# A perceiver kernel: the order of the opening transfers, and keys ahead of queries

## The diff under test

The queue's order becomes: two context tiles, w_k, six context tiles, w_v, w_q. TensorE transposes five context tiles and the bias rows, then computes a key tile of batch 0 (its eight products with w_k's high part first, then the four with the low part), context tile 5, the other key tile of batch 0, context tiles 6 and 7, x, the key tiles of batch 1, and the value tiles with the queries behind the first and their transposes behind the second. Five matmuls on context data between tile 5 and x (`keep_clock(5)`) are gone. ScalarE and VectorE follow that order; VectorE's statistics of x move from behind context tile 2 to behind tile 4 and the copy of the rows.

```diff
@@ bank_plan @@
-    order = [("ctx", t) for t in range(6)] + [("x", 0), ("ctx", 6), ("ctx", 7), ("Q", 0, 0), ("rows",)]
-    order += [("K", 0, 0, 0), ("QT", 0, 0)] + [("K", 0, 0, i) for i in range(1, 4)]
-    order += [("V", 0, 0, i) for i in range(4)]
+    order = [("ctx", t) for t in range(5)] + [("rows",), ("K", 0, 0, 0), ("ctx", 5), ("K", 0, 0, 2), ("ctx", 6)]
+    order += [("ctx", 7), ("x", 0), ("K", 0, 0, 1), ("K", 0, 0, 3), ("V", 0, 0, 0), ("Q", 0, 0)]
+    order += [("V", 0, 0, 1), ("QT", 0, 0), ("V", 0, 0, 2), ("V", 0, 0, 3)]
@@ SyncE @@
             for t, d in enumerate(d_ctx):
                 r = (t % 4) * P
                 sp.dma_start(ctx_in[:, t, :], ctx_4096[t // 4, r:r + P, :]).then_inc(d, 16)
-            load_kv((0, 0), "k")
+                if t == 1:
+                    load_kv((0, 0), "k")
+            load_kv((0, 0), "v")
             for k, d in enumerate(d_wq0):
                 sp.dma_start(wq_sb[:, k, :], WQ[0][k * P:(k + 1) * P, 0:8 * HD]).then_inc(d, 16)
-            load_kv((0, 0), "v")
@@ TensorE @@
             def turn_norm(layer):
                 for name in fills.get(f"x{layer}", []):
                     general(name)
-                if layer == 0:
-                    pe.wait_ge(ctx_hi_done, S // P)
-                    keep_clock(5)
-                elif layer == 4:
+                if layer == 4:
                     keep_clock(14)
                 pe.wait_ge(xn_done, layer + 1)
                 turn_x(("x", layer))
...
             def keys0(p, i):
                 j, b = i // 2, i % 2
+                stationary = lambda n, k: (wk_hi, wk_lo)[n][:, k, j * HD:(j + 1) * HD]
+                moving = lambda n, k: ctx_of(n, k, slice(b * S, (b + 1) * S))
+                if p == 0 and i < 2:
+                    for t in range(4 * b, 4 * b + 4):
+                        emptied(pe, ("ctx", t))
+                if p == 0 and i == 0:
+
+                    pe.wait_ge(hi_done, 1)
+                    a = take(("K", 0, p, i))
+                    for k in range(KT):
+                        for n in range(2):
+                            pe.matmul(a[:, :], stationary(0, k), moving(n, k), start=(k == 0 and n == 0), stop=False)
+                    split_ready(0, p, 0)
+                    for k in range(KT):
+                        mm = pe.matmul(a[:, :], stationary(1, k), moving(0, k), start=False, stop=(k == KT - 1))
+                    mm.then_inc(a_full, 1)
+                    return
                 if i == 0:
                     split_ready(0, p, 0)
-                if p == 0 and i == 0:
-                    emptied(pe, ("ctx", 6))
-                    emptied(pe, ("ctx", 7))
                 a = take(("K", 0, p, i))
-                thrice(a[:, :], lambda n, k: (wk_hi, wk_lo)[n][:, k, j * HD:(j + 1) * HD],
-                       lambda n, k: ctx_of(n, k, slice(b * S, (b + 1) * S))).then_inc(a_full, 1)
+                thrice(a[:, :], stationary, moving).then_inc(a_full, 1)
...
-            for t in range(6):
+            for t in range(5):
                 ctx_tile(t)
-            turn_norm(0)
-            for t in range(6, 8):
-                ctx_tile(t)
-            queries(0, 0)
             pe.wait_ge(d_rows, 128)
             a = take(("rows",))
             pe.transpose(a[:, 0:50], rows[0:50, :], ident[0:50, 0:50]).then_inc(a_full, 1)
             keys0(0, 0)
+            ctx_tile(5)
+            keys0(0, 2)
+            ctx_tile(6)
+            ctx_tile(7)
+            turn_norm(0)
+            keys0(0, 1)
+            keys0(0, 3)
+            by_token(("V", 0, 0, 0), (wv_hi, wv_lo), 1)
+            queries(0, 0)
+            by_token(("V", 0, 0, 1), (wv_hi, wv_lo), 1)
             turn_queries(0, 0)
-            for i in range(1, 4):
-                keys0(0, i)
-            for i in range(4):
+            for i in (2, 3):
                 by_token(("V", 0, 0, i), (wv_hi, wv_lo), 1)
@@ ScalarE @@
-            for t in range(8):
+            def context_hi(t):
                 full(act, ("ctx", t))
                 act.activation(ctx_hi[:, :, t * P:(t + 1) * P], bank(("ctx", t))[:, :]
                                .rearrange("p (k n) -> p k n", k=KT), ACT.Copy).then_inc(ctx_hi_done, 1)
+
+            context_hi(0)
+            context_hi(1)
             split_hi(0, 0, "K")
+            for t in range(2, 5):
+                context_hi(t)
+            general(("K", 0, 0, 0))
+            context_hi(5)
+            general(("K", 0, 0, 2))
+            context_hi(6)
+            context_hi(7)
+            split_hi(0, 0, "V")
+            general(("K", 0, 0, 1))
+            general(("K", 0, 0, 3))
             general(("Q", 0, 0))
-            split_hi(0, 0, "V")
-            for i in range(4):
-                general(("K", 0, 0, i))
@@ VectorE @@
-            for t in range(8):
+            def context_lo(t):
                 name = ("ctx", t)
                 dve.wait_ge(ctx_hi_done, t + 1)
                 full(dve, name)
                 c = slice(t * P, (t + 1) * P)
                 dve.tensor_tensor(ctx_lo[:, :, c], bank(name)[:, :].rearrange("p (k n) -> p k n", k=KT),
                                   ctx_hi[:, :, c].bitcast(F32), ALU.subtract).then_inc(empties(name), 1)
-                if t == 2:
-                    dve.wait_ge(d_x, 16)
-                    stats()
-                elif t == 4:
-                    normalise(0)
-                elif t == 5:
-                    turned_x(0)
+
+            for t in range(5):
+                context_lo(t)
             copy(("rows",), colw[:, 0:50], bank(("rows",))[:, 0:50])
+            dve.wait_ge(d_x, 16)
+            stats()
+            context_lo(5)
+            normalise(0)
+            context_lo(6)
+            context_lo(7)
+            turned_x(0)
             emptied(dve, ("rows",))
             link(dve.tensor_scalar(bqs[:, :], colw[:, 0:NH], SCALE, None, ALU.mult))
             link(dve.scalar_tensor_tensor(out=qkw[:, :], in0=colw[:, 48:49], scalar=SCALE, in1=colw[:, 49:50],
                                           op0=ALU.mult, op1=ALU.mult))
+            for i in range(2):
+                general(("V", 0, 0, i))
             general(("QT", 0, 0))
-            for i in range(4):
+            for i in range(2, 4):
                 general(("V", 0, 0, i))
```

## The program it belongs to

```
x = x + L0_xattn(layernorm(x), ctx_4096, Wq, bq, Wkv, bkv, Wo, bo)
    q = query @ Wq + bq                      # 32 heads of 128
    k, v = split(kv @ Wkv + bkv)             # 8 key/value heads of 128
    attn = softmax(q k^T / sqrt(128)); o = attn v; return o @ Wo + bo
x = x + L0_attn(layernorm(x), w_gate, w_up, w_down)   # and four more sublayers
```

## The kernel as it stood

| | before |
|---|---|
| time, median of 3 runs | 477.71 us (476.9 to 478.22) |
| profiled execution | 476.19 us, span 474.4 us |
| TensorE (PE) busy | 439.1 us, 93% |
| VectorE (DVE) busy | 215.3 us, 45% |
| ScalarE (ACT) busy | 173.2 us, 37% |
| GpSimd (POOL) busy | 77.9 us, 16% |
| PE busy, 0 to 5 us, 10 to 12 us, 20 to 25 us | 1.14, 1.22, 5.00 us |
| DMA, 5 to 10 us, 10 to 12 us | 366, 404 GB/s |

### Its profile

The page is one execution under the profiler, slowest core; times in us unless marked ns, Lnnn a source line. Parts: engine busy times, 40 slices in busy tenths (PEclk is TensorE's granted clock), DMA queues, the critical chain, the costliest instruction groups (busy, mean ns, idle before and its releaser), DMA issues.

```text
span 474.4 us, 7454 instructions
## 1 busy us (share of the span) xinstructions
PE 439.1 (93%) x2851; PEld 329.0 (69%) x2851; DVE 215.3 (45%) x564; ACT 173.2 (37%) x515; POOL 77.9 (16%) x89
## 2 busy tenths in 40 slices
PE   5999999999999979999999199999999999999984
PEld 4596796797589566599998046585766866675552
DVE  4213233134132543399999821332535235543555
ACT  4322322232231541547666103337445245441020
POOL 4421021003002100114413201121322013000001
PEclk9999999999999999999999679999999999999997
DMA  8961500920480498031522501991676140040000
GB/s 297 370 240 59 208 1 8 358 80 0 153 291 1 149 346 247 4 93 58 202 68 83 183 1 53 328 373 42 226 263 236 36 171 8 1 178 1 0 1 11
DMA packets 40819, 64.38 MB, mean 136 GB/s; under 512 B 3950, under 2 KB 21518, under 8 KB 40784
## 3 DMA queue, kind: packets, MB, share of 16 engines
q1 hardware_dynamic: 40304, 63.64, 38.5%
q10 hardware_dynamic: 224, 0.23, 0.1%
q0 software_dynamic: 256, 0.04, 0.1%
HBM read 63.77 MB, written 0.13 MB: 135 GB/s over the span
## 4 chain that ended last, share of the span: by engine, by line
PE 70%; DVE 19%; DMA 4%; ACT 2%; issue 2%; SPq 1%; POOL 1%; POOLq 0%; DVEq 0%
PE bankA L534 29%; PE bankTO L713 6%; PE bankW L730 6%; PE bankA L514 5%; PE bankS L684 5%; DVE work L1451 3%; PE bankTO L693 3%; DVE work L1433 3%; DMA wq_sb<-in_L_attn_w_gate 2%; DMA wq_sb<-in_L_xattn_Wq 2%; DVE small L1453 2%; PE bankW L817 2%; PE bankA L630 2%; PE bankA L579 1%; DVE small L1435 1%
## 5 line engine op out<-in xcount | busy, mean ns | idle before, releaser
L534 PE MATMUL bankA<-wv_hi,ctx_hi 128*128 128x256 f32 x256 | 74.7, 292 | 0.0
L534 PE MATMUL bankA<-wv_hi,ctx_lo 128*128 128x256 f32 x256 | 72.4, 283 | 0.0
L534 PE MATMUL bankA<-wv_lo,ctx_hi 128*128 128x256 f32 x256 | 72.4, 283 | 0.0
L534 PEld LDWEIGHTS bankA<-wv_hi,ctx_hi 128*128 128x128 f32 x256 | 49.0, 191 | 3.1 <-issue 2.6
L534 PEld LDWEIGHTS bankA<-wv_lo,ctx_hi 128*128 128x128 f32 x256 | 49.1, 192 | 0.6 <-issue 0.5
L534 PEld LDWEIGHTS bankA<-wv_hi,ctx_lo 128*128 128x128 f32 x256 | 49.0, 192 | 0.0
L1215 DVE COPY kv<-bankA 128x512 f32<-128x512 f32 (+1 forms) x22 | 14.8, 678 | 50.4 <-PE bankA L534 45.6
L534 PE MATMUL bankA<-wk_hi,ctx_hi 128*128 128x256 f32 x128 | 37.1, 290 | 0.0
L534 PE MATMUL bankA<-wk_lo,ctx_hi 128*128 128x256 f32 x128 | 36.2, 283 | 0.0
L534 PE MATMUL bankA<-wk_hi,ctx_lo 128*128 128x256 f32 x128 | 36.2, 283 | 0.0
L1142 POOL TENSOR_TENSOR wk_lo<-wk_in,wk_hi 128x1024 fp32r<-128x1024 f32 x8 | 19.0, 2374 | 104.4 <-ACT wk_hi L950 104.4
(11 more groups left out here) (235 smaller groups left out, 823.1 us busy)
## 6 DMA issues: line engine op xcount, KB each, us to landing
wo_sb<-in_L_xattn_Wo SPq DMA_DIRECT2D x8, 2048.0 KB, 8.8
wq_sb<-in_L_xattn_Wq SPq DMA_DIRECT2D x7, 2048.0 KB, 9.0
wk_in<-in_L_xattn_Wk SPq DMA_DIRECT2D x8, 512.0 KB, 7.3
wv_in<-in_L_xattn_Wv SPq DMA_DIRECT2D x8, 512.0 KB, 8.2
wq_sb<-in_L_ffn_w SPq DMA_DIRECT2D x12, 256.0 KB, 3.4
wq_sb<-in_L_attn_w_gate SPq DMA_DIRECT2D x10, 256.0 KB, 4.6
wq_sb<-in_L_attn_w_up SPq DMA_DIRECT2D x10, 256.0 KB, 5.8
wo_sb<-in_ctx SPq DMA_DIRECT2D x8, 256.0 KB, 4.7
```

Source lines behind the costliest of these rows:

```text
L534: mm = pe.matmul(dst, st(a, k), mv(b, k), start=(k == 0 and n == 0), stop=(k == KT - 1 and n == 2))
```

## On the chip

Change in run time: +1.2%.

The changed kernel takes 483.68 us (median of 4 runs, 482.97 to 484.58) against 477.97 us of the kernel before: the ratio is 1.0121, 95% interval 1.0092 to 1.0149, so it is 5.7 us slower.

What follows compares the result with a forecast made beforehand. The end of TensorE's dense key and value stretch was taken to set the time: low part at 15.3 plus 27.7 of work gives 43.0, 2.3 later than 40.73; forecast 480.0 us, range 477.2 to 482.0.

Steps and rivals of the forecast that it cites:

- the queries' 3.58 in the dense stretch: Pair 0's queries, formerly hidden between the pieces of w_q, cost 3.58 us in the dense stretch; before, about 1.1 was exposed.
- the low part of w_k as what holds the first key tile: The first key tile's last third needs w_k's low part from GpSimd, ready at 15.3; break-even would need it by 13.0.
- the chain that holds the low part: On VectorE and GpSimd: split at 10.9, copy 0.2, statistics 1.2, inverse root 0.6, low part 2.35, giving 15.3.
- a wait of 1.4 for the last context tile: TensorE waits about 1.4 us for the last context tile's eviction and split before the keys of batch 1.
- the fifth context split at 10.9: VectorE's fifth split, at 10.70 before, ends at 10.9: statistics (1.06) no longer ahead, w_k's 512 KB (about 1.3) ahead.
- the forecast of 43.0 for the end of the values: TensorE's dense stretch of keys and values ends at 43.0, 2.3 later than 40.73.
- the remaining work, put at 27.7: TensorE's work left at 15.3: key and value tiles, queries, their turning, three context tiles, x and a wait, 27.7 us.
- the first key tile's eight high products by 12: TensorE has used up its eight high products by 12 and idles some 3 us until w_k's low part.
- The rival, the order of transfers: Posed with the follow-up runs: the new order of transfers in the opening is the loss; no chance given.

## Afterwards

### Why the direction was right and the size too small

**The main cause.** The queries' 3.58 us used to run between the pieces of w_q, in time in which TensorE waited for transfers anyway; only their last 1.08 us came behind the last piece, as this row of the chain of waits before shows:

```profile
16.34 1.08 PE bankA L514 x4
```

The change puts them into the dense stretch, in which TensorE goes from keys to values with next to no gap, and the keys do not start early enough to pay for it. With that one move made in the kernel before, and only the order of the copies following it, the time was 483.51 us, ratio 1.0106 (1.0079 to 1.0133), against 1.0121 of the whole change; the values of pair 0 ended at 45.94 us, with the whole change at 46.13, before at 40.72. In the move alone the rest of the loss was a slow start of the keys (about 2.0, less 0.4 for starting earlier); in the whole change it is the late context tiles, less what the early start saved. The reverse, the changed kernel with the queries alone put back, was not run.

**The account.** Keys take products of the context with a high and with a low part of their weights w_k; ScalarE makes the high part and GpSimd the low one. Both kernels enter the dense stretch at the same time: before, the keys start at 17.61, behind the last piece of w_q; after, the first key tile's high products are done by then, and its low products run from 17.57. What is left then decides. After, it is 3.58 for the queries, 0.44 for context tile 5, and 2.77 for tiles 6 and 7, x and the wait for the last tile's split (21.95 to 24.72), all of which were done by 17.61 in the kernel before: 6.79 more. Against it stands 1.78 saved on the first key tile (1.17 left instead of 2.95), and 0.4 more went on the other key and value tiles. That makes 5.4, the measured 5.41. The early start bought eight products, 1.8 us of work.

**What the prediction had right.** It named this shape: the queries' 3.58 in the dense stretch, the low part of w_k as what holds the first key tile, the chain that holds the low part (fifth context split, statistics, inverse root, 2.35 for the low part itself), and a wait of 1.4 for the last context tile (1.49). It forecast slower, and so it was; the size, 2.3 us against 5.7, was too small.

**The step that failed: the fifth context split at 10.9.** The low part hangs on VectorE's fifth context split, which ended at 10.70 before. The prediction moved it back by 1.3, for w_k's 512 KB now ahead of its tile in the queue, and forward by 1.06, for the statistics that no longer run ahead of it. It ended at 13.27. Rows of the kernel before, tiles 2 to 5 on TensorE and tiles 4 and 5 on ScalarE:

```profile
6.02 3.25 PE L483 MATMUL bankA<-csts,wo_sb 128*128 128x128 f32 x16 [0.17 <-DMA wo_sb<-in_ctx]
...
8.81 1.09 ACT L1066 ACTIVATE ctx_hi<-bankA 128x512 fp32r<-128x512 f32 x2 [0.19 <-PE bankA L483]
```

Before, the transposes of context tile 2 began at 6.02, and those of tiles 2 to 4 were done at 8.81. After, with w_k third in the queue, tile 2's began only when its transfer had landed, at 9.09: 3.07 later, not 1.3. Tiles 2 to 4 took about the same, 2.84 against 2.79. From there to the end of the fifth split it was 1.34 against 1.89, so that moving the statistics saved 0.55, not 1.06. These two terms make nearly all of the 2.4. The 3.07 is from two executions: with the low part alone made earlier and with the transfers alone changed, which have the same order in the queue, tile 2's transposes began at 8.38 and 8.74; with the old transfers under the new order of work they began at 6.55. By any of these the delay was 1.8 or more. Why w_k held up the tile behind it by more than 1.3 was not found.

Everything behind the split came as reckoned: 4.16 from its end to the low part's, against 4.4 in the prediction. So the low part was ready at 17.43 and not at 15.3: 2.1 of the 3.1 by which the forecast of 43.0 for the end of the values missed 46.13. The other 1.0 is the remaining work, put at 27.7 and measured at 28.70 from the low part to the last value.

**A picture that was wrong without hurting the sum.** The prediction had TensorE finish the first key tile's eight high products by 12 and idle for 3 us. They began at 12.77 and came every 0.43 us, to 16.5; the idle time was 1.04. With only the low part made earlier on GpSimd the time was 481.62 us (ratio 1.0059, 1.0027 to 1.0092), and the values ended 0.96 earlier, of which some 0.7 was tile 2's earlier landing in that execution. Were the wait alone the loss, they would have ended about 3 earlier. With only TensorE kept busy ahead of the keys, by ten matmuls on the identity, the products ran at full rate, the wait grew to 2.4, and the next key tile took 4.31 instead of 2.78; nothing was gained (482.77 us, ratio 1.0123, 1.0086 to 1.0160). With both edits the time was 480.47 us, still slower than before by 0.66% (0.43 to 0.88%), since the stretch from first key to last value was 30.42 against 23.1 and began only 4.0 earlier.

**The rival, the order of transfers.** The new order alone, under the old order of work, cost 2.4 at the end of the values (the last piece of w_q landed at 18.71 instead of 16.30; 479.96 us, ratio 1.0046, 1.0015 to 1.0077). With the old order of transfers put back under the new order of work the values ended 1.3 earlier, still 4.1 later than before (482.74 us, ratio 1.0082, 1.0058 to 1.0105). It is a part of the loss, not the cause of it.

**Open.** The profiled execution after is 7.4 us longer than the one before, not 5.4 to 5.7. Some 1.5 of it arise at 177 to 180 us, where after a wait for weights the granted clock was 0.50 in the changed kernel and 1.00 before. In the same place it was 0.50 to 0.57 with the low part made earlier, with that and the ten matmuls, with the transfers alone changed and with the queries alone moved, but 1.00 with the ten matmuls alone and with the old transfers under the new order of work. So it follows neither order alone; what sets it stays open. The five matmuls that the change takes out were not tested by themselves. They stood behind context tile 5, and in the changed kernel the products from 17.57 on came at full rate, so nothing in its trace points to them.

### What to carry to other kernels

Work that stands between waits for transfers costs only what is left of it when the last transfer lands: before moving it, ask what will fill the waits instead and from when, by the last of all inputs of what takes its place. Reckon the end of the dense stretch as its start plus all that is left in it, and compare both. An early start that holds only part of a tile's inputs is worth the products done, at the rate that TensorE has just then, here 1.8 us.

### What the hardware showed that was not expected

- Matmuls of 512 columns in the opening started 0.43 us apart, against 0.23 later, while the granted clock of that stretch (12.7 to 16.5 us) reads 1.00. In the kernel with the queries alone moved, the same spacing of 0.43 (18.23 to 18.66) stands at 17.2 to 20.8 us beside a granted clock of 0.50, the lower of the two levels (1.2 GHz). So the spacing shows the lower level in the opening, where the clock column does not. The Trainium skill, "TensorE: Matmul & The Clock Gate", Part 1, gives 426.7 ns start to start for 512 columns at 1.2 GHz and 215.7 at 2.4; the trace's 0.43 agrees with the first, and its 0.23 is about 0.01 us above the second.
- TensorE fell to the lower level in or behind two waits. In the kernel with the ten matmuls it had no work from 14.4 to 16.87, resumed at a granted clock of 1.00 (17 to 18 us) and stood at 0.50 from 19 to 21. In the one with the queries moved it had none from 13.3 to 17.24 and resumed at 0.50. Behind the changed kernel's wait of 1.49 us before 24.72 the clock stayed at 1.00.
- The order of transfers, with the same bytes in the queue, cost more than the bytes that went ahead: w_v's 512 KB ahead of w_q are about 1.3 us at the spacing of w_q's pieces (15.00 to 16.30), and w_q's last piece landed at 18.71 with the transfers alone changed and at 19.0 in the changed kernel, against 16.30, 16.7 and 16.8 in the three profiles with the old order: 1.9 to 2.7 later. From 4 to 6 us the transfers moved 299 to 309 GB/s in those three and 232 to 291 in the five with the new order. What slows them was not tested.
- VectorE's small bias scaling took 2.37 us after (24.72, 128x32), to 27.09, where it took 0.18 before, while GpSimd ran w_v's low part (24.66, 2.39, to 27.05). TensorE did not wait for it. The Trainium skill, "SBUF — State Buffer", section "Who interferes with whom", says that VectorE in its two-port modes, which a tensor_scalar can enter, shares a pair of ports with GpSimd, and that whoever issues first has the pair for the whole instruction while the other is blocked; the two rows agree with that.
